# The diagonal mask of a causal attention, taken from 256 products on TensorE to 160 selects on GpSimd

## The chip, the cores and the metric

The kernel runs on one core of one Trainium2 chip. The metric is the device time of one execution in microseconds (us), the median of several. TensorE is PE in the rows (PEld is its weight load), VectorE is DVE, ScalarE is ACT, GpSimd is POOL, and SyncE, which issues most of the transfers, is SP.

## What is computed

One layer of a small language model: 4 sequences of 512 tokens and 256 channels. Token rows are gathered and a position table added; then attention with 16 heads of 16 channels, whose queries and keys pass through a latent of 32 with a rotation; then a mixture of 16 routed experts (4 for each token) and 2 shared ones.

```
q_lat = q @ q2l_w.T + q2l_b            # likewise k_lat, v_lat; then rotation of q_lat and k_lat
q_for_k = q_lat @ wqk_w.T + wqk_b
att = einsum('bhql,bhkl->bhqk', q_for_k, k_lat) * L ** (-0.5)
att = where(causal, att, -inf);  att = softmax(att)
y = einsum('bhqk,bhkl->bhql', att, v_lat) @ l2o_w.T + l2o_b
h = h + y @ cproj_w.T + cproj_b
h = h + moe(layernorm(h))              # top 4 of 16 experts, weights from sigmoid scores
```

## The kernel before

The attention runs over 16 groups g of four heads (0 to 3 are the first sequence, and so on). Each group has three kinds of tiles. **max** (11 tiles, PE L664, with a mask product L666) computes scores with queries on the partitions, and VectorE reduces each tile to row maxima (L947). **maxT** transposes these (L672); they are copied and a transfer puts them as row 97 of the stacked queries, `qstack`, so that the next product subtracts the maximum. **score** (10 units, PE L685) computes the scores anew with keys on the partitions, into one of three banks; ScalarE takes the exponential of the whole bank (L801) into one of ten slots of `probs`. **values** (four pieces j, in the order 0, 1, 3, 2; PE L702) multiplies the exponentials with the value rows into one bank, which ScalarE copies out (L808).

A score unit holds one or two tiles of up to 512 columns: units 0 to 3 one tile (key block 0 of a head, 512 columns), units 4 to 7 two tiles (384 and 128 columns), units 8 and 9 two tiles of 256. Each of the 16 tiles of a group has one 128x128 block on the diagonal, its first 128 columns. There the keys that come after the query must count nothing, and a second product adds -1e30 to them in the bank (L687, a bf16 identity times `mask_kq`, 128 columns): 16 in each group, 256 in all. `values` piece 0 needs units 0 to 3, pieces 1 and 3 need units 4 to 7, piece 2 needs units 8 and 9.

The order of the work is one list of pieces, written out by position within a group, that all engines walk in turn; each engine issues what the piece asks of it and skips the others. `max` of group g+1 and `score` of group g alternate; the piece (values, g, 0) stands after score unit 6, and (values, g, 1), (maxT, g+1), (values, g, 3), (values, g, 2) follow the last score. Between them lie the rest: rotations (`rope`, on PE L634, VectorE L928, then on GpSimd `rope_sum` L539 twice and `rope_parts` L546 twice in each of groups 0 to 11), norms (`stats`: GpSimd L517 and L519), `bias` (GpSimd L534, four in each sequence), routing on VectorE. In group 12 `place` works out (VectorE) where the first half's tokens go, and in groups 13 and 14 `scatter` issues 32 indirect transfers from GpSimd (L1272), in eight pieces of four. The normalisation of sequence 2's rows, in group 13, waits for the first 16 of them to land. In groups 14 and 15 `weights` splits the experts' weights: ScalarE casts (L1159), VectorE or GpSimd takes the remainder (L1163), and the transfer of the weights after next waits for that. The experts follow (L1370, L1429), then the last transfers.

Of the kernel before, what the change touches and what calls it, by code (L numbers as in the profile page):

```python
# [18 lines left out]
ALU = mybir.AluOpType  # L19
# [206 lines left out]
def build_program(nc, io):  # L226
# [4 lines left out]
    with ExitStack() as ctx:  # L231
        def sem(name):
            return ctx.enter_context(nc.semaphore(name))
# [68 lines left out]

        ident_b, mask_kq, mask_qk, before_me, all_ones = (masks[:, k, :] for k in range(5))
        not_first, thresholds, tile_index = parts["not_first"], parts["thresholds"], parts["tile_index"]
# [42 lines left out]
        mx_mm, mx_red, maxT_ready = sem("mx_mm"), sem("mx_red"), sem("maxT_ready")  # L347
        st_mm, st_exp = sem("st_mm"), sem("st_exp")
        val_ready, pv_mm = sem("val_ready"), sem("pv_mm")
# [202 lines left out]
        def pool_rope_parts(pool, u, x):  # L552
            if u >= EARLY_ROPES:
                rope_lo_part(pool, nc.gpsimd.tensor_tensor, u, x)

        def dve_embed(dve, b):
            if b == 0:
                embed(dve, nc.vector.tensor_tensor, b)
# [115 lines left out]
        def pe_score(pe, g, u):  # L674

            if u == 0:
                wait_maxrow(pe, g)
            if g == 0:
                pe.wait_ge(minus_ready, len(kstack))
            k = g * ST_UNITS + u  # L680
            if k >= 3:
                pe.wait_ge(st_exp, k - 2)
            bank = st_banks[k % 3]
            for h, j, col in ST_TILES[u]:
                nc.tensor.matmul(bank[:, col:col + T - P * j], kstack[g % NSTACK][:, h, j * P:(j + 1) * P],  # L685
                                 qstack[g % NSTACK][:, h, j * P:T], start=True, stop=False)
                mm = nc.tensor.matmul(bank[:, col:col + P], ident_b, mask_kq, start=False, stop=True)  # L687
            mm.then_inc(st_mm, 1)

        def pe_values(pe, g, j):  # L690

            pe.wait_ge(st_exp, ST_UNITS * g + 1 + max(WHERE[(h, j)][0] for h in range(GH)))
            if j == 0:
# [794 lines left out]
        def sp_combine(sp, t):  # L1488
# [6 lines left out]
            "pool": dict(embed=pool_embed, stats=pool_stats, bias=pool_bias, rope_sum=pool_rope_sum,  # L1495
                         rope_parts=pool_rope_parts, scatter=pool_scatter, weights=pool_weights, gather=pool_gather_y),
            "pe": dict(fold_values=pe_fold_values, fold_rest=pe_fold_rest, xT=pe_xT, rope=pe_rope, latq=pe_latq,
# [133 lines left out]
```

## Time and profile before

| | |
|---|---|
| median of 3 runs | 649.06 us (648.42 to 654.01) |
| the profiled execution | 652.25 us, its span 649.8 us |
| granted TensorE clock, mean | 0.891 of full speed |
| busy PE, DVE, ACT, POOL | 542.7 (84%), 416.6 (64%), 272.8 (42%), 263.5 us (41%) |
| L687, the mask products of score | 256, 59.5 us busy, 242 ns each |
| L685, the score products | 256, 92.4 us busy, 413 ns each |

The busy time of a product runs from its start to its modelled end, and products overlap; what one costs the engine is the distance from its start to the next start. The span (first to last instruction) is 2.45 us under the execution's own time.

### The profile page before, as it was taken

The numbers are of one execution on the slowest core, as the hardware profiler recorded it, in microseconds if no ns is written. First come the engines' busy times: TensorE is split into PE (matmuls) and PEld (weight loads), VectorE is DVE, ScalarE is ACT, GpSimd is POOL, SyncE is SP. The second block draws the span as 40 slices with busy tenths as digits, with TensorE's granted clock in tenths as the row PEclk, the third lists the DMA queues.
The fourth block names the chain that finished last, engine by engine and source line by source line (L and its number), as shares of the span: only waits on it lengthen the run. The fifth ranks groups of instructions, "written<-read, shape, count | busy, mean of one in ns | idle before, by whom it ended". The sixth has DMA issues, their size and how long they took to land.

```text
span 649.8 us, 11648 instructions
## 1 busy us (share of the span) xinstructions
PE 542.7 (84%) x3814; PEld 432.8 (67%) x3814; DVE 416.6 (64%) x913; ACT 272.8 (42%) x529; POOL 263.5 (41%) x253
## 2 busy tenths in 40 slices
PE   4678999989999799999888965798899999999300
PEld 3466666657776567766565534797899999999300
DVE  6876666766769767696864733558555557775442
ACT  2121344435444345434524445263466666654100
POOL 6834241452403414133277521330774044622573
PEclk9787899989999899999978568978899999999755
DMA  7278869786895877959596542242687578973242
GB/s 245 88 92 103 130 112 173 142 144 114 127 165 116 150 130 93 182 117 170 84 193 207 158 112 94 74 147 82 225 278 261 187 229 257 282 237 119 90 129 79
DMA packets 71895, 99.35 MB, mean 153 GB/s; under 512 B 8320, under 2 KB 51872, under 8 KB 71840
## 3 DMA queue, kind: packets, MB, share of 16 engines
q1 hardware_dynamic: 64928, 79.74, 56.0%
q0 software_dynamic: 6912, 18.88, 9.5%
q8 instruction: 33, 0.54, 0.4%
q14 instruction: 22, 0.18, 0.1%
HBM read 35.55 MB, written 37.75 MB: 113 GB/s over the span
## 4 chain that ended last, share of the span: by engine, by line
PE 58%; DVE 18%; POOL 7%; DMA 7%; issue 6%; ACT 2%; SPq 1%; POOLq 0%; DVEq 0%; ACTq 0%
PE bank L1370 13%; PE bank L1429 6%; PE bank L664 5%; PE bank L634 5%; PE bank L685 4%; PE bank L721 4%; PE bank L702 4%; PE bank L646 4%; DVE rowmax L947 4%; PE bank L1301 3%; DVE prod L928 3%; POOL xg_dram L1272 2%; PE bank L1390 2%; PE bank L666 2%; DMA qstack<-rowmaxT 2%
## 5 line engine op out<-in xcount | busy, mean ns | idle before, releaser
L947 DVE TENSOR_REDUCE rowmax<-bank 128x1 f32<-128x512 f32 (+3 forms) x176 | 108.2, 636 | 55.1 <-PE bank L666 54.5
L801 ACT ACTIVATE probs<-bank 128x512 f32<-128x512 f32 x160 | 93.2, 597 | 95.1 <-PE bank L687 93.6
L685 PE MATMUL bank<-qstack,kstack 97*128 97x512 f32 (+3 forms) x256 | 92.4, 413 | 8.8 <-DMA qstack<-rowmaxT 7.7
L664 PE MATMUL bank<-kstack,qstack 96*128 96x512 f32 (+3 forms) x256 | 94.7, 415 | 4.0 <-DVE rowmax L947 3.7
L539 POOL TENSOR_TENSOR prod<-prod 128x512 f32<-128x512 f32 x28 | 35.2, 1277 | 149.8 <-DVE prod L928 149.8
L1272 POOL DMA_INDIRECT xg_dram<-xrow,slot x64 | 64.4, 1006 | 57.0 <-DVE slot L1237 38.2
L1370 PE MATMUL bank<-wex,xb_hi 128*128 x384 | 73.1, 288 | 2.4 <-issue 2.1
L664 PEld LDWEIGHTS bank<-kstack,qstack 96*128 96x128 f32 x256 | 54.4, 215 | 22.5 <-DVE rowmax L947 15.2
L1384 DVE TENSOR_TENSOR hs<-bank,hs 128x256 f32<-128x256 f32 x64 | 27.1, 423 | 59.2 <-ACT hs L1379 59.2
L685 PEld LDWEIGHTS bank<-qstack,kstack 97*128 97x128 f32 x256 | 55.3, 216 | 13.0 <-DMA qstack<-rowmaxT 9.3
L1370 PEld LDWEIGHTS bank<-wex,xb_hi 128*128 128x128 f32 x384 | 60.7, 194 | 3.8 <-issue 3.5
L666 PE MATMUL bank<-masks 128*128 128x128 bf16 x256 | 60.6, 244 | 0.0
L687 PE MATMUL bank<-masks 128*128 128x128 bf16 x256 | 59.5, 242 | 0.0
L1471 POOL DMA_INDIRECT xn<-y_dram,slot x32 | 30.5, 953 | 70.8 <-issue 36.7
L1370 PE MATMUL bank<-wex,xb_lo 128*128 x192 | 54.8, 286 | 0.0
L1379 ACT ACTIVATE hs<-bank 128x256 f32<-128x256 f32 x64 | 24.6, 384 | 70.6 <-PE bank L1370 70.5
L702 PE MATMUL bank<-probs,val 128*32 128x256 f32 (+3 forms) x512 | 49.2, 485 | 5.2 <-ACT probs L801 5.2
L1321 DVE TENSOR_TENSOR xb_lo<-bank,xb_hi 128x512 fp32r<-128x512 f32 (+1 forms) x64 | 39.8, 621 | 13.7 <-ACT xb_hi L1313 13.6
L666 PEld LDWEIGHTS bank<-masks 128*128 128x128 bf16 x256 | 26.5, 103 | 23.5 <-issue 14.3
L1429 PE MATMUL bank<-wex,hidr_hi 128*128 x192 | 41.3, 308 | 0.0
L687 PEld LDWEIGHTS bank<-masks 128*128 128x128 bf16 x256 | 26.2, 102 | 22.2 <-issue 10.7
L1163 POOL TENSOR_TENSOR wex<-wstage,wex 128x768 fp32r<-128x768 f32 x11 | 20.0, 1821 | 45.7 <-ACT wex L1159 45.7
(187 smaller groups left out, 1284.5 us busy)
## 6 DMA issues: line engine op xcount, KB each, us to landing
xg_dram<-zrow SPq DMA_DIRECT2D x48, 256.0 KB, 9.0
xg<-xg_dram SPq DMA_DIRECT2D x48, 256.0 KB, 3.6
y_dram<-ysb SPq DMA_DIRECT2D x48, 256.0 KB, 3.5
qstack<-qlat_hi SPq DMA_DIRECT2D x32, 256.0 KB, 7.6
kstack<-krope_hi SPq DMA_DIRECT2D x64, 128.0 KB, 5.0
wstage<-in_experts SPq DMA_DIRECT2D x18, 384.0 KB, 3.5
qstack<-qlat_lo SPq DMA_DIRECT2D x16, 256.0 KB, 9.3
kstack<-krope_lo SPq DMA_DIRECT2D x32, 128.0 KB, 4.6
```

The source lines that it names most:

```text
L539: tt(prod[:, x, :], prod[:, x, :], prod[:, 3 - x, :], (ALU.subtract, ALU.add)[x]).then_inc(sum_roped, 1)
L664: nc.tensor.matmul(bank[:, col:col + width], qstack[g % NSTACK][0:96, h0 + h, i * P:(i + 1) * P], kstack[g % NSTACK][0:96, h0 + h, 0:width ...
L666: mm = nc.tensor.matmul(bank[:, col + i * P:col + width], ident_b, mask_qk, start=False, stop=True)
L685: nc.tensor.matmul(bank[:, col:col + T - P * j], kstack[g % NSTACK][:, h, j * P:(j + 1) * P], qstack[g % NSTACK][:, h, j * P:T], start=Tru ...
L687: mm = nc.tensor.matmul(bank[:, col:col + P], ident_b, mask_kq, start=False, stop=True)
L702: mm = nc.tensor.matmul(pv_bank[32 * h:32 * h + 32, j * P:T], val[:, j, g % NGB * GH + h, :], probs[:, (g * ST_UNITS + u) % P_SLOTS, col:c ...
L801: nc.scalar.activation(probs[:, k % P_SLOTS, :], st_banks[k % 3][:], ACT.Exp, scale=SCORE_SCALE).then_inc(st_exp, 1)
L947: nc.vector.tensor_reduce(rowmax[:, h0:h0 + heads, i], mx_banks[k % 2][:, 0:heads * width].rearrange("p (h w) -> p h w", h=heads), AX_X, A ...
L1272: nc.gpsimd.indirect_dma_start(out=xg_dram[c], out_offset=bass.IndirectOffsetOnAxis(ap=slot[:, j:j + 1], axis=0), in_=xrow[b % 2][:, t, :] ...
L1321: nc.vector.tensor_tensor(out, bank[:, 0:width], hi.bitcast(F32), ALU.subtract).then_inc(xb_lo, 1)
L1370: mm = nc.tensor.matmul(bank[:, k * GU:(k + 1) * GU], lhs, moving(n, k, first, offsets), start=(j == 0), stop=(j == len(terms) - 1))
L1429: mm = nc.tensor.matmul(out, lhs, moving(n, k, first, offsets_of[n]), start=(j == 0 and not (shared and k)), stop=(j == 2 and not (shared ...
```

## The change

The mask product leaves the score unit. The exponential is taken of unmasked scores, and a new piece function of GpSimd, called for each score unit, waits for that unit's exponential and writes zero into the part of the diagonal block where the key comes after the query, in place, with one select over one block (units 0 to 3) or two blocks (units 4 to 9). `values` waits for that instead of for the exponential.

```
-        ident_b, mask_kq, mask_qk, before_me, all_ones = (masks[:, k, :] for k in range(5))
+        ident_b, _, mask_qk, before_me, all_ones = (masks[:, k, :] for k in range(5))
...
+        def pool_score(pool, g, u):
+
+            k = g * ST_UNITS + u
+            pool.wait_ge(st_exp, k + 1)
+            cols = [col for _, _, col in ST_TILES[u]]
+            blocks = probs[:, k % P_SLOTS, :].rearrange("p (n w) -> p n w", w=P)
+            blocks = blocks[:, 0, :] if len(cols) == 1 else blocks[:, 0:cols[1] // P + 1:cols[1] // P, :]
+            nc.gpsimd.affine_select(out=blocks, in_=blocks, pattern=[[0, len(cols)], [1, P]][2 - len(cols):],
+                                    compare_op=ALU.is_ge, fill=0.0, base=0,
+                                    channel_multiplier=-1).then_inc(later_zeroed, 1)
...
             for h, j, col in ST_TILES[u]:
-                nc.tensor.matmul(bank[:, col:col + T - P * j], kstack[g % NSTACK][:, h, j * P:(j + 1) * P],
-                                 qstack[g % NSTACK][:, h, j * P:T], start=True, stop=False)
-                mm = nc.tensor.matmul(bank[:, col:col + P], ident_b, mask_kq, start=False, stop=True)
+                mm = nc.tensor.matmul(bank[:, col:col + T - P * j], kstack[g % NSTACK][:, h, j * P:(j + 1) * P],
+                                      qstack[g % NSTACK][:, h, j * P:T], start=True, stop=True)
             mm.then_inc(st_mm, 1)
 
         def pe_values(pe, g, j):
 
-            pe.wait_ge(st_exp, ST_UNITS * g + 1 + max(WHERE[(h, j)][0] for h in range(GH)))
+            pe.wait_ge(later_zeroed, ST_UNITS * g + 1 + max(WHERE[(h, j)][0] for h in range(GH)))
...
-                         rope_parts=pool_rope_parts, scatter=pool_scatter, weights=pool_weights, gather=pool_gather_y),
+                         rope_parts=pool_rope_parts, score=pool_score, scatter=pool_scatter, weights=pool_weights, gather=pool_gather_y),
```

TensorE at the end of a group, before: scores of units 8 and 9 (L685) with their masks, then the value pieces 1, 3 and 2 around the transpose of the maxima.

```order
L685 MATMUL bank<-qstack,kstack 128x256 [waits st_exp,minus_ready]
L687 MATMUL bank<-masks 128x128
L685 MATMUL bank<-qstack,kstack 128x256
L687 MATMUL bank<-masks 128x128
L702 MATMUL bank<-probs,val 32x384 [waits st_exp]
L702 MATMUL bank<-probs,val 32x384 x3
L672 MATMUL bank<-ident,rowmax 16x128 [waits mx_red,prod_ready]
L702 MATMUL bank<-probs,val 32x128 [waits st_exp]
```

And in the changed kernel, whose lines are numbered 10 or 11 higher there:

```order
L696 MATMUL bank<-qstack,kstack 128x256 [waits st_exp,minus_ready]
L696 MATMUL bank<-qstack,kstack 128x256
L712 MATMUL bank<-probs,val 32x384 [waits later_zeroed]
L712 MATMUL bank<-probs,val 32x384 x3
L683 MATMUL bank<-ident,rowmax 16x128 [waits mx_red,prod_ready]
L712 MATMUL bank<-probs,val 32x128 [waits later_zeroed]
```

The two masks are gone, and each value piece waits for GpSimd's semaphore.

GpSimd in groups 5 and 6, before: the sums and remainders of one rotation in each group, and a norm between.

```order
L539 TENSOR_TENSOR prod<-prod 128x512 [waits prod_ready] x2
L546 TENSOR_TENSOR krope_lo<-prod,krope_hi 128x512 [waits rope_hi,k_in1] x2
L517 TENSOR_SCALAR rstd<-meanvar 128x4 [waits xn_ready,ln_aggr]
L519 TENSOR_TENSOR rstd<-rstd,neghalf 128x4 [waits ln_eps]
L539 TENSOR_TENSOR prod<-prod 128x512 [waits prod_ready] x2
L546 TENSOR_TENSOR qrope_lo<-prod,qrope_hi 128x512 [waits rope_hi,filled] x2
```

The changed kernel, from the last remainder of group 5 to that of group 6:

```order
L546 TENSOR_TENSOR krope_lo<-prod,krope_hi 128x512 [waits rope_hi,k_in1]
L517 TENSOR_SCALAR rstd<-meanvar 128x4 [waits xn_ready,ln_aggr]
L519 TENSOR_TENSOR rstd<-rstd,neghalf 128x4 [waits ln_eps]
L563 AFFINE_SELECT probs<-probs 128x2x128 [waits st_exp] x4
L563 AFFINE_SELECT probs<-probs 128x128 [waits st_exp] x4
L563 AFFINE_SELECT probs<-probs 128x2x128 [waits st_exp]
L539 TENSOR_TENSOR prod<-prod 128x512 [waits prod_ready] x2
L563 AFFINE_SELECT probs<-probs 128x2x128 [waits st_exp] x3
L546 TENSOR_TENSOR qrope_lo<-prod,qrope_hi 128x512 [waits rope_hi,filled]
L563 AFFINE_SELECT probs<-probs 128x2x128 [waits st_exp] x2
L546 TENSOR_TENSOR qrope_lo<-prod,qrope_hi 128x512 [waits rope_hi,filled]
```

The selects of units 6 to 9 of group 5 stand behind the norm, those of units 5 to 7 of group 6 behind both sums, and those of units 8 and 9 behind a remainder.

GpSimd from the end of group 11 to group 15, before:

```order
L546 TENSOR_TENSOR krope_lo<-prod,krope_hi 128x512 [waits rope_hi,k_in1] x2
L1272 DMA xg_dram<-xrow,slot 6144x256 [waits zero_in0,slots_ready]
L1272 DMA xg_dram<-xrow,slot 6144x256 x15
L517 TENSOR_SCALAR rstd<-meanvar 128x4 [waits xn_ready,ln_aggr]
L519 TENSOR_TENSOR rstd<-rstd,neghalf 128x4 [waits ln_eps]
L1272 DMA xg_dram<-xrow,slot 6144x256 x16
L1163 TENSOR_TENSOR wex<-wstage,wex 128x768 [waits ex_hi] x7
```

The changed kernel in group 13:

```order
L1282 DMA xg_dram<-xrow,slot 6144x256 [waits zero_in0,slots_ready]
L1282 DMA xg_dram<-xrow,slot 6144x256 x3
L563 AFFINE_SELECT probs<-probs 128x128 [waits st_exp]
L1282 DMA xg_dram<-xrow,slot 6144x256 x4
L563 AFFINE_SELECT probs<-probs 128x128 [waits st_exp]
L1282 DMA xg_dram<-xrow,slot 6144x256 x4
L563 AFFINE_SELECT probs<-probs 128x128 [waits st_exp] x2
L1282 DMA xg_dram<-xrow,slot 6144x256 x4
L563 AFFINE_SELECT probs<-probs 128x2x128 [waits st_exp] x2
L517 TENSOR_SCALAR rstd<-meanvar 128x4 [waits xn_ready,ln_aggr]
L519 TENSOR_TENSOR rstd<-rstd,neghalf 128x4 [waits ln_eps]
L563 AFFINE_SELECT probs<-probs 128x2x128 [waits st_exp]
```

The 16 transfers that stood in a row have the selects of units 0 to 3 between them; four more transfers and then the selects of units 7 to 9 follow, and the selects of group 14 stand in the same way between the last twelve transfers.

## Rows read from the trace of the kernel before

**Rows 1.** Busy time by stretch: attention up to the scatter, and its last groups.
```profile
core 0: us, PE busy (x) PEld busy (x) DVE busy (x) ACT busy (x) POOL busy (x), PEclk, DMA share, GB/s
60.00:204.00 144.00, 138.08 (x955) 95.26 (x955) 100.88 (x195) 62.68 (x110) 49.64 (x44) 0.95 0.78 134
204.00:304.00 100.00, 93.82 (x681) 65.58 (x680) 75.89 (x170) 44.01 (x78) 30.81 (x28) 0.98 0.80 138
...
345.00:396.00 51.00, 39.30 (x200) 24.38 (x199) 22.82 (x58) 22.94 (x40) 23.62 (x19) 0.60 0.54 162
```

**Rows 2.** Timeline of PE at full clock (start, duration): rotation, scores with masks.
```profile
192.26 0.39 PE L634 MATMUL bank<-xT_hi,wlat_hi 128*128 128x512 f32 x1
192.48 0.40 PE L634 MATMUL bank<-xT_hi,wlat_lo 128*128 128x512 f32 x1
...
195.40 0.42 PE L685 MATMUL bank<-qstack,kstack 97*128 97x384 f32 x1
195.66 0.23 PE L687 MATMUL bank<-masks 128*128 128x128 bf16 x1
195.70 0.31 PE L685 MATMUL bank<-qstack,kstack 97*128 97x128 f32 x1
195.84 0.23 PE L687 MATMUL bank<-masks 128*128 128x128 bf16 x1
195.88 0.36 PE L664 MATMUL bank<-kstack,qstack 96*128 96x256 f32 x1
```

**Rows 3.** Groups of POOL's instructions: busy us, mean ns, then idle before.
```profile
L539 POOL TENSOR_TENSOR prod<-prod 128x512 f32<-128x512 f32 x28 | 35.2, 1277 | 149.8 <-DVE prod L928 149.8
L534 POOL TENSOR_TENSOR h_all<-h_all,consts 128x256 f32<-128x256 f32 x16 | 13.0, 839 | 3.5 <-DVE xn L909 3.5
L519 POOL TENSOR_TENSOR rstd<-rstd,neghalf 128x4 f32<-128x4 f32 x8 | 8.4, 1044 | 0.7
L504 POOL MEMSET zrow<- 128x256 f32 x1 | 0.3, 312 | 0.0
```

**Rows 4.** Timeline of POOL and ACT, end of group 6.
```profile
196.37 2.51 POOL L539 TENSOR_TENSOR prod<-prod 128x512 f32<-128x512 f32 x2 [17.11 <-DVE prod L928]
200.46 1.33 POOL L546 TENSOR_TENSOR qrope_lo<-prod,qrope_hi 128x512 fp32r<-128x512 f32 x1 [1.57 <-ACT qrope_hi L785]
203.11 0.58 ACT L808 COPY pvs<-bank 128x512 f32<-128x512 f32 x1 [1.07 <-PE bank L702]
```

**Rows 5.** Timeline of POOL and ACT, second half of group 5.
```profile
170.58 2.54 POOL L539 TENSOR_TENSOR prod<-prod 128x512 f32<-128x512 f32 x2 [5.45 <-DVE prod L928]
174.86 1.27 POOL L546 TENSOR_TENSOR krope_lo<-prod,krope_hi 128x512 fp32r<-128x512 f32 x1 [1.74 <-ACT krope_hi L785]
176.67 1.27 POOL L546 TENSOR_TENSOR krope_lo<-prod,krope_hi 128x512 fp32r<-128x512 f32 x1 [0.54 <-ACT krope_hi L785]
182.06 0.58 ACT L808 COPY pvs<-bank 128x512 f32<-128x512 f32 x1 [1.21 <-PE bank L702]
```

**Rows 6.** The chain that ended last, scatters one and two, the sixteenth's landing, the maxima.
```profile
318.96 1.55 POOL xg_dram L1272
...
320.81 0.96 POOL xg_dram L1272
...
338.52 4.37 DMA xg_dram<-xrow,slot
...
344.91 5.19 DMA qstack<-rowmaxT
```

**Rows 7.** Timeline of ACT and PE, groups 13 and 14: first exponential, piece 1, copy, piece 0.
```profile
328.53 0.60 ACT L801 ACTIVATE probs<-bank 128x512 f32<-128x512 f32 x1 [3.91 <-PE bank L687]
342.75 0.85 PE L702 MATMUL bank<-probs,val 128*32 128x384 f32 x8
344.66 0.58 ACT L808 COPY pvs<-bank 128x512 f32<-128x512 f32 x1 [1.21 <-PE bank L702]
363.90 1.94 PE L702 MATMUL bank<-probs,val 128*32 128x512 f32 x8
```

More of the change, by code:

```diff
@@ L347, in build_program @@
         mx_mm, mx_red, maxT_ready = sem("mx_mm"), sem("mx_red"), sem("maxT_ready")
-        st_mm, st_exp = sem("st_mm"), sem("st_exp")
+        st_mm, st_exp, later_zeroed = sem("st_mm"), sem("st_exp"), sem("later_zeroed")
         val_ready, pv_mm = sem("val_ready"), sem("pv_mm")
```

## The prediction

> **What bounds the kernel now.** The busy times by stretch come first [rows 1]. From 60 to 304 us, groups 0 to 11, TensorE is busy 231.9 of 244 us, VectorE 176.8, ScalarE 106.7, GpSimd 80.5. TensorE sets the pace there and GpSimd is two thirds idle. From 345 to 396 us this no longer holds: TensorE is busy 39.3 of 51 us, and that at a granted clock of 0.60. The chain that ended last says what bounds that end: it runs through the scatters on GpSimd, the landing of the sixteenth, and then the transfer of the row maxima [rows 6]. The timeline of TensorE gives what a mask costs, that of GpSimd what its new work meets. So a change that takes from TensorE and gives to GpSimd can win before 304 us, and can only lose where GpSimd already stands in the chain.
>
> **What is removed.** The mask's own mean, 242 ns, is no price, since products overlap. From start to start a tile of 384 columns with its mask takes 195.70 - 195.40 = 0.30 us, and one of 128 with its mask 0.18 [rows 2]. Without a mask between, 512 columns take 0.22 to 0.23 us [rows 2], so 384 take some 0.17: the mask costs 0.13. The 0.04 us from the mask to its successor are only a part of it; the rest is that the product behind the short mask starts slowly. I take 0.12 us for each mask, since the shortest tile has less to give: 16 x 0.12 = 1.9 us a group, 256 x 0.12 = 31 us in all. That is the most that TensorE can get at full clock.
>
> **What a select costs.** The trace before has none. The nearest rows [rows 3] are a memset of 256 columns, 0.31 us, which only writes, and sums of two operands, 0.84 us for 256 columns and 1.28 for 512, which read twice. A select reads once, compares and writes: for 256 elements (two blocks) I take 0.65 us, between them and nearer the sum because of the comparison; for one block 0.42, as some 0.2 us are paid at any length. The bounds are 0.35 us, just above the memset, and 1.0 us for two blocks, since four elements of a power took 1.04 [rows 3]: on this engine the body can cost more than the elements. By the Trainium skill (GPSIMD Engine Reference, section 3.1, Elementwise) the best one-operand loop takes 1.8 cycles an element at 1.2 GHz, an estimate of 0.38 us for 256; the sum by that would be the low one, worked out below from 0.35. No row here shows a one-operand pass of that length. A group has four selects of one block and six of two: 4 x 0.42 + 6 x 0.65 = 5.6 us. GpSimd has room for that on average. The question is the latency, as the engine works in order.
>
> **Even groups (0, 2, ... 10).** In group 6 VectorE releases the two sums at 196.37 us [rows 4]; that release comes late, and what follows on GpSimd is now a queue: both sums 2.51, the selects of units 5, 6 and 7 (1.95), one remainder 1.28, the selects of units 8 and 9 (1.30). That ends at 203.4. Value piece 2, its four products and the hand-over to ScalarE take 0.6 more, so the copy that ended the group at 203.11 [rows 4] comes at 204.0. Over the six even groups the distance from sums to copy is 6.4 to 7.1 us, mean 6.7, against 7.64 now: +0.9. The anchor itself comes 0.5 earlier, four masks of units 0 to 3. Net +0.4 each, +2.4 in all: the 1.9 us of the masks are gone.
>
> **Odd groups.** In group 5 the sums start at 170.58 [rows 5]. With the selects of units 2 and 3 the engine is free at 174.0; the first remainder waits for ScalarE until 174.86 and ends at 176.1; units 4 and 5 to 177.4; the second remainder, ready at 176.67 [rows 5], to 178.7; the norm's two instructions (1.26) to 180.0; units 6 to 9 (2.6) to 182.6; with 0.6 the copy comes at 183.2 instead of 182.06 [rows 5]. Less 0.2 for the anchor, +0.9. The same count for groups 1, 3, 7, 9 and 11 gives +1.6, +3.0 (embedding and bias stand between the selects), 0.0, +0.9 and +2.2. Sum of the odd ones +8.6. Group 12 has no rotation and gains some 1.3. Together +9.7. TensorE waited 12.1 us for others between 60 and 304 us [rows 1]; a third of that, 4 us, should vanish under the new waits. **Groups 0 to 12: +6 us.** A later value piece also holds pv_out and the next group's exponentials on ScalarE, which wait for the same slots; these are already counted, since TensorE waits first. The maxima's transpose stands between pieces 1 and 3, so a late unit 7 delays the next group's first score too.
>
> **The scatter (groups 13, 14).** Here GpSimd issues 32 transfers, one every 1.27 us, from 318.96 us on [rows 6], and the selects stand between them. The first four end at 324, but the select of unit 0 waits for an exponential that ends at 329.1 [rows 7], and with it the other 28 transfers wait; that release is the cost of a queue in order. Then: select 0.42, four transfers 5.1, select, four, two selects, four: 346.4; selects of units 4 and 5, norm 1.3, unit 6: 349.7; four transfers: 354.9; unit 7: 355.6. Value piece 1 of group 13 started at 342.75 [rows 7]; now it cannot before 355.6: **+12.9**. The sixteenth transfer is issued 7 us later too, but its landing, which the maxima's transfer awaited [rows 6], comes before that and adds nothing. In group 14 a transfer of maxima that took 5.2 us [rows 6] gives a little back, TensorE starts some 11.5 us late, and the remaining twelve transfers with their selects end at 375.1, when piece 0 (363.90 before [rows 7]) is due at 375.4: hidden, barely. At the half clock of this stretch the masks that are gone would free 1.9 to 4 us, but the chain is then on GpSimd and on the weights' loop of transfer, cast and remainder, whose remainder on GpSimd is 12 us later as well. At the end the selects of units 7 to 9 of group 15 stand behind a remainder of 1.8 us: +1.5. **Groups 13 to 15: +13 us.** What follows, experts and last transfers, keeps its length and moves along.
>
> **The sum.** 652.25 + 6 + 13 = 671 for the profiled execution, which was 3.2 us above its median of 649.06; so **668 us**, 2.9% slower.
>
> **Rivals.** (1) The select is cheap, 0.35 us for two blocks and 0.25 for one. Even groups: 2.51 + 1.28 + 5 x 0.35 + 0.6 = 6.1 against 6.7, with the anchor -1.1; odd groups -0.2 on average; with group 12 -9 us. The scatter loses 2.5 of its 13: +10.5. Together +1.5: **651 us**, no difference. For it: the copy-like body. Against it: every GpSimd row with operands is far dearer. Chance 0.17.
> (2) The waits are absorbed as well and TensorE keeps its gain in the thirteen full-clock groups: -1.9 x 13 = -25, scatter +8: **632 us**, the only way to faster. It needs GpSimd to be ahead of TensorE at every group's end, against rows 4 and 5. Chance 0.06.
> (3) The select is dear, 1.0 us for two blocks, 0.6 for one. Even groups +2.2 each, 13; odd 21; less 4: +29, scatter and end +17: **695 us**. It decides from some 0.85 us on. Chance 0.15.
> (4) The clock falls. The granted clock is 0.95 to 0.98 up to 304 us, where TensorE hardly rests, and 0.60 behind the waits of group 13 and 14 [rows 1]. Now it rests 1 to 2 us at each group's end. If half of the thirteen groups lose 3 us of products to the half clock, half of that time is added again, 7 x 1.5 = 10 us: **678 us**. The Trainium skill (TensorE: Matmul & The Clock Gate, Part 1) has the clock throttled by default and released by activity; the trace agrees for the stretches up to 304 us, but from 345 us on the clock stayed low on average although TensorE was busy for three quarters of the time. Chance 0.12.
> That the change does something else is out: the program has 160 selects and 256 products fewer. The forecast keeps 0.50.
>
> **How the numbers follow.** A measurement of this kernel tells about 1% from nothing. Faster by over 1% is rival 2 with a bit of rival 1: 0.07. Within 1% is most of rival 1 and the low edge of the forecast: 0.17. Slower by over 1% is the rest, 0.76. The range takes in rival 1 and nearly all of rival 3 and leaves out rival 2: 648 to 694 us. Its ends are those of the select's price.
>
> **What would show it.** In the profile after: the selects' mean time, the one number all hangs on; TensorE's idle time at the value products, put down to GpSimd's selects, 1 to 3 us a group, where before there is none of that kind; in group 13 a gap of 8 us or more ahead of piece 1, behind a scatter; an exponential that holds the scatters; score tiles of 384 columns at 0.17 us apart. The forecast is wrong if the selects take under 0.4 us, if the copies that end groups 0 to 12 come no closer or further apart than before (16 to 24 us), or if the gap of group 13 is absent.

## The result, and the profile after

The changed kernel takes **667.49 us** (median; 666.08 to 671.12), the kernel before beside it 649.16 (648.42 to 654.01): a ratio of **1.030** (95% interval 1.026 to 1.034), slower by 18.3 us on the medians. The forecast was 668. Its profiled execution took 666.81 us with a span of 664.9, against 652.25 and 649.8 before. The total was met; how it comes about is another matter.

By stretch (busy us and instructions of PE, PEld, DVE, ACT, POOL, then TensorE's clock, DMA share, GB/s), after, in the stretches of [rows 1]:

```profile
60.00:204.00 144.00, 125.04 (x819) 85.11 (x818) 99.82 (x187) 61.46 (x110) 73.65 (x114) 0.94 0.79 134
204.00:304.00 100.00, 88.15 (x572) 59.47 (x572) 76.48 (x165) 42.09 (x75) 43.75 (x71) 0.92 0.76 127
345.00:396.00 51.00, 31.64 (x173) 18.60 (x174) 23.13 (x55) 18.82 (x32) 35.64 (x48) 0.65 0.51 158
```

From 60 to 304 us TensorE is busy 213.2 us instead of 231.9, GpSimd 117.4 instead of 80.5. The 18.7 us that TensorE no longer works became waiting, not time. (The windows stand still while the program moves, so they hold a little less of it after than before.)

What the removed mask was worth on TensorE, and what the select costs on GpSimd: two lines of TensorE's timeline at full clock, then the costliest groups of the page, then the selects of that stretch by shape.

```profile
196.90 0.48 PE L696 MATMUL bank<-qstack,kstack 97*128 97x384 f32 x2
197.22 0.28 PE L675 MATMUL bank<-kstack,qstack 96*128 96x128 f32 x1
```
```profile
L563 POOL TENSOR_SCALAR_AFFINE_SELECT probs<-probs 128x256 f32<-128x256 f32 (+1 forms) x160 | 59.9, 388 | 144.4 <-ACT probs L811 144.1
...
L712 PE MATMUL bank<-probs,val 128*32 128x256 f32 (+3 forms) x512 | 56.1, 540 | 36.9 <-POOL probs L563 36.5
```
```profile
L563 POOL TENSOR_SCALAR_AFFINE_SELECT probs<-probs 128x256 f32<-128x256 f32 x66 | 25.9, 415 | 30.0 <-ACT probs L811 30.0
L563 POOL TENSOR_SCALAR_AFFINE_SELECT probs<-probs 128x128 f32<-128x128 f32 x48 | 14.0, 292 | 89.7 <-ACT probs L811 89.7
```

The two score tiles of 384 and 128 columns that took 0.30 + 0.18 = 0.48 us with their masks [rows 2] take 197.22 - 196.90 = 0.32 us together: 0.16 for two masks, less than the 0.24 of the forecast. A select of two blocks takes 0.42 us and one of a single block 0.29, not 0.65 and 0.42. TensorE waits 36.5 us at the value products for the selects, a wait that did not exist.

The best measure of where the time goes is the copy that ends each group. After minus before, in us, from the two timelines of ScalarE (groups 0 to 15):

```
group    0    1    2    3    4    5    6    7    8    9   10   11   12   13    14    15
late  -1.0 -1.0 -1.1 +2.3  0.0 -0.7 +2.9 +4.4 +2.6 +1.9 +5.5 +6.2 +7.0 +18.5 +16.4 +14.9
```

Three jumps stand out: +3.4 in group 3, +3.6 each in groups 6 and 10, and +11.5 in group 13. All that follows the attention keeps its length: the table ends at +14.9, and the two spans differ by 15.1. These are differences of two single executions, and that of the kernel before stood 3.2 us above its median, so the medians show 3 us more than the table; no row says where those lie. A single group can also move without a change to it: run 2 below alters nothing ahead of group 13, and its copies still fall 1.6 us behind in group 10.

**Group 3** is what the forecast saw. GpSimd, then TensorE:

```profile
134.13 2.33 POOL L494 TENSOR_TENSOR h_all<-h_all,pos_enc 128x1024 f32<-128x1024 f32 x1
136.43 1.40 POOL L534 TENSOR_TENSOR h_all<-h_all,consts 128x256 f32<-128x256 f32 x2
137.78 0.41 POOL L563 TENSOR_SCALAR_AFFINE_SELECT probs<-probs 128x256 f32<-128x256 f32 x1
```
```profile
138.24 1.51 PE L712 MATMUL bank<-probs,val 128*32 128x384 f32 x8 [5.87 <-POOL probs L563]
```

The select of 0.41 us stands behind 3.7 us of embedding and bias, and the value piece waits 5.87 us for it.

**Group 6** is not. TensorE first, then GpSimd, then VectorE over the same 5 us:

```profile
199.03 0.85 PE L712 MATMUL bank<-probs,val 128*32 128x384 f32 x8 [0.38 <-POOL probs L563]
204.12 0.37 PE L683 MATMUL bank<-ident,rowmax 128*16 128x128 f32 x1 [4.23 <-DVE rowmax L957]
```
```profile
198.95 1.28 POOL L546 TENSOR_TENSOR qrope_lo<-prod,qrope_hi 128x512 fp32r<-128x512 f32 x1
200.17 0.77 POOL L563 TENSOR_SCALAR_AFFINE_SELECT probs<-probs 128x256 f32<-128x256 f32 x2
200.91 1.27 POOL L546 TENSOR_TENSOR qrope_lo<-prod,qrope_hi 128x512 fp32r<-128x512 f32 x1
```
```profile
199.04 1.21 DVE L1030 TENSOR_TENSOR rt<-rt 128x16 f32<-128x16 f32 x1
...
200.94 1.31 DVE L1040 TENSOR_TENSOR rt<-rt 128x64 f32<-128x64 f32 x1
...
202.69 1.28 DVE L957 TENSOR_REDUCE rowmax<-bank 128x2 f32<-128x512 f32 x2
```

The selects are on time here: the piece waits 0.38 us. TensorE stands 4.23 us for VectorE's last row maxima, which stand behind routing steps of 16 and 64 columns that take 1.2 and 1.3 us. Before, the same two steps took a sixth of that or less, and the row maxima began 2.1 us earlier:

```profile
199.34 0.17 DVE L1020 TENSOR_TENSOR rt<-rt 128x16 f32<-128x16 f32 x1
...
199.91 0.22 DVE L1030 TENSOR_TENSOR rt<-rt 128x64 f32<-128x64 f32 x1
...
200.56 1.28 DVE L947 TENSOR_REDUCE rowmax<-bank 128x2 f32<-128x512 f32 x2
```

Each long step of VectorE begins beside an instruction of GpSimd and ends with it: 199.04 to 200.25 beside the remainder of 198.95 to 200.23, 200.94 to 202.25 beside that of 200.91 to 202.18. The Trainium skill (SBUF — State Buffer, section "SBUF: two separate sides") says that VectorE with two operands in SBUF and GpSimd lock one pair of ports for a whole instruction, and the other is blocked; the trace agrees, with 1.21 us for a step of 0.17. The two instructions of GpSimd are the rotation's remainders, not selects. The kernel before has them too, but there the first begins at 200.46 [rows 4], when both steps are over. The selects stretch some shorter steps as well: three of 16 columns take 0.31 to 0.44 us beside them.

**Group 13**, GpSimd and then TensorE:

```profile
335.79 0.29 POOL L563 TENSOR_SCALAR_AFFINE_SELECT probs<-probs 128x128 f32<-128x128 f32 x1 [1.90 <-ACT probs L811]
...
358.44 0.96 POOL L1282 DMA_INDIRECT xg_dram<-xrow,slot  x1 [0.30 <-issue]
359.41 1.12 POOL L563 TENSOR_SCALAR_AFFINE_SELECT probs<-probs 128x256 f32<-128x256 f32 x3
```
```profile
359.88 1.51 PE L712 MATMUL bank<-probs,val 128*32 128x384 f32 x8 [7.06 <-POOL probs L563]
```

The value piece starts behind the twentieth scatter and the select of unit 7, at 359.88 instead of 342.75 [rows 7]; 7.0 of these 17.1 us were already lost by the end of group 12. The chain that ended last then runs over the experts' weights (start, us):

```profile
378.50 1.79 POOL wex L1173
380.36 3.13 DMA wstage<-in_experts
```

This remainder on GpSimd began at 363.50 before, so it is 15.0 us late and the end with it.

### The profile page after: what moved, and what is told of

Its sections match the earlier page's. It is cut to its first block, busy times and chain, and to the rows that moved or that the text cites. A ratio compares the mean times of both kernels' runs of the same rounds, so it can differ in the third digit from the quotient of the medians.

```text
span 664.9 us, 11297 instructions
## 1 busy us (share of the span) xinstructions
PE 523.3 (79%) x3558; PEld 412.4 (62%) x3558; DVE 422.5 (64%) x913; ACT 271.3 (41%) x529; POOL 318.9 (48%) x413
## 4 chain that ended last, share of the span: by engine, by line
PE 50%; DVE 19%; POOL 17%; issue 6%; DMA 4%; ACT 2%; POOLq 0%; DVEq 0%; SPq 0%; ACTq 0%
PE bank L1380 13%; PE bank L1439 6%; PE bank L645 6%; DVE prod L938 4%; PE bank L657 4%; DVE rowmax L957 4%; PE bank L712 4%; POOL xg_dram L1282 3%; PE bank L731 3%; PE bank L675 3%; PE bank L1311 3%; POOL probs L563 3%; POOL prod L539 2%; PE bank L1400 2%; POOL xn L1481 2%
## 5 line engine op out<-in xcount | busy, mean ns | idle before, releaser
L563 POOL TENSOR_SCALAR_AFFINE_SELECT probs<-probs 128x256 f32<-128x256 f32 (+1 forms) x160 | 59.9, 388 | 144.4 <-ACT probs L811 144.1
L675 PE MATMUL bank<-kstack,qstack 96*128 96x512 f32 (+3 forms) x256 | 92.2, 405 | 9.0 <-DVE rowmax L957 8.8
L712 PE MATMUL bank<-probs,val 128*32 128x256 f32 (+3 forms) x512 | 56.1, 540 | 36.9 <-POOL probs L563 36.5
L1282 POOL DMA_INDIRECT xg_dram<-xrow,slot x64 | 62.8, 981 | 40.4 <-DVE slot L1247 22.1
L696 PE MATMUL bank<-qstack,kstack 97*128 97x512 f32 (+3 forms) x256 | 76.3, 370 | 3.6 <-DMA qstack<-rowmaxT 2.0
L677 PE MATMUL bank<-masks 128*128 128x128 bf16 x256 | 61.3, 246 | 0.0
L696 PEld LDWEIGHTS bank<-qstack,kstack 97*128 97x128 f32 x256 | 44.9, 209 | 8.8 <-ACT probs L811 3.2
L677 PEld LDWEIGHTS bank<-masks 128*128 128x128 bf16 x256 | 26.8, 105 | 29.1 <-issue 22.4
L712 PEld LDWEIGHTS bank<-probs,val 128*32 128x32 f32 x512 | 12.9, 124 | 48.0 <-POOL probs L563 43.4
L1380 PEld LDWEIGHTS bank<-wex,xb_lo 128*128 128x128 f32 x192 | 38.0, 198 | 0.0
```

The lines of the kernel that those rows point to most:

```text
L563: nc.gpsimd.affine_select(out=blocks, in_=blocks, pattern=[[0, len(cols)], [1, P]][2 - len(cols):], compare_op=ALU.is_ge, fill=0.0, base=0 ...
L675: nc.tensor.matmul(bank[:, col:col + width], qstack[g % NSTACK][0:96, h0 + h, i * P:(i + 1) * P], kstack[g % NSTACK][0:96, h0 + h, 0:width ...
L677: mm = nc.tensor.matmul(bank[:, col + i * P:col + width], ident_b, mask_qk, start=False, stop=True)
L696: mm = nc.tensor.matmul(bank[:, col:col + T - P * j], kstack[g % NSTACK][:, h, j * P:(j + 1) * P], qstack[g % NSTACK][:, h, j * P:T], star ...
L712: mm = nc.tensor.matmul(pv_bank[32 * h:32 * h + 32, j * P:T], val[:, j, g % NGB * GH + h, :], probs[:, (g * ST_UNITS + u) % P_SLOTS, col:c ...
L1282: nc.gpsimd.indirect_dma_start(out=xg_dram[c], out_offset=bass.IndirectOffsetOnAxis(ap=slot[:, j:j + 1], axis=0), in_=xrow[b % 2][:, t, :] ...
```

## The experiments

The table of late copies suggests the first theory, that of the forecast: two losses that add up, one over groups 0 to 12 from the queue on GpSimd, one of the scatter. The profile adds a part to it: in groups 6 and 10 it is the routing on VectorE that GpSimd holds. The rivals are that TensorE's clock does the damage (it falls after these waits), and that the masks' time was never worth anything. The "copies" below are those of the table: where a group's copy comes in a run's profiled execution, against that of the kernel before. The ratio of each run is against runs of the kernel before on the same chip; their medians are 650.16 for the first four, 649.65 for the next four, 650.08 for the last four, with single runs from 643.9 to 654.8.

**1 and 2. Each half alone.** A tuple says which groups have selects; the others keep mask and wait as before.

```
+SELECTED = tuple(range(13))        # second run: (13, 14, 15)
 pool_score:   +  if g not in SELECTED: return
 pe_score:     +  if g not in SELECTED: mm = nc.tensor.matmul(bank[:, col:col + P], ident_b, mask_kq, ...)
 pe_values:    +  else: pe.wait_ge(st_exp, ST_UNITS * g + 1 + last)
```

> Selects in groups 0 to 12 only; groups 13 to 15 keep the mask products and their value pieces wait for the exponential. Theory A (two separate losses: some 7 us up to group 12, where the copies that end the groups are later than before, and some 11 us in groups 13 to 15 behind the scatters): 649 + 7 = 656 us. Theory B (the scatters are the whole loss; what is late before them is caught up later in any case): 649 us.

> Selects in groups 13 to 15 only, masks before. Theory A: 649 + 11 = 660 us, with the gap ahead of value piece 1 of group 13 as in the changed kernel. Theory B: 667 us, all of the loss. If the groups before were the whole loss it would be 649 us.

Measured: selects in groups 0 to 12 alone 657.89 us, ratio 1.010 (1.007 to 1.014); in groups 13 to 15 alone 657.83, ratio 1.012 (1.010 to 1.014). 7.7 + 7.7 = 15.4 of the 18.3 us: **two losses, nearly independent and of one size**; each of the three figures can be off by 1 to 2 us, so the missing 2.9 say nothing. In the second kernel the copies are 1.5 us late at group 12, then +13.2, +10.7, +9.1: the same jump of 11.7 in group 13 as in the full change, of which two groups give back 4.

**3. Without the two routing groups.**

```
-SELECTED = tuple(range(13))
+SELECTED = tuple(g for g in range(13) if g not in (6, 10))
```

> Selects in groups 0 to 12 without 6 and 10, the two that hold most of the routing of a sequence on VectorE. Theory A1 (in groups 6 and 10 the routing's two-operand steps on VectorE are held up while GpSimd works, the last row maxima come late, and each group loses 3.6 us): 656 - 7 = 649 us. Rival A2 (each even group loses some 0.4 to 1 us to the queue on GpSimd, as the prediction had it, and 6 and 10 are no different): 654 to 655 us.

Measured: 652.62 us, ratio 1.005 (1.002 to 1.007), **5.3 us less than the first run**, for two groups of thirteen. The reading is TensorE's wait for the row maxima in group 6, first in the kernel with all thirteen and then in this one:

```profile
207.26 0.37 PE L686 MATMUL bank<-ident,rowmax 128*16 128x128 f32 x1 [4.23 <-DVE rowmax L966]
```
```profile
202.09 0.27 PE L686 MATMUL bank<-ident,rowmax 128*16 128x128 f32 x1 [0.32 <-DVE rowmax L966]
```

4.23 us have become 0.32. Groups 3, 11 and 12 still lose 3.4, 2.5 and 1.0 us. So the loss of groups 0 to 12 is mostly two groups in which VectorE is held, and beside them the queue of group 3.

**4. Only the groups without a long queue.** Left out of the selects are 3 (embedding), 6 and 10 (routing), 7, 11 and 12, and the scatter's.

```
+SELECTED = (0, 1, 2, 4, 5, 8, 9)
```

> Selects in groups 0, 1, 2, 4, 5, 8 and 9 only, where GpSimd has neither embedding, bias nor scatters to do and VectorE no long routing. Theory A1: these groups keep part of what their 112 masks cost TensorE (0.9 us at group 0, some 0.7 to 1.9 in the others): 649 - 4 = 645 us. Rival: the gains seen in groups 4, 5, 8 and 9 were only the making up of what groups 3 and 7 had lost: 649 us, no difference.

Measured over ten runs: **645.20 us, ratio 0.994** (0.991 to 0.998), faster than both kernels. It is the best version that I found, though the gain is some 5 us of the 13 that 112 masks at 0.12 us would be, and single runs of the two kernels overlap (643.2 to 651.3 us here, 644.8 to 652.4 before). Its windows show TensorE busy and at full clock where the changed kernel rests (first line 60 to 304 us, then the end of group 6 and of group 10); behind it the same three of the kernel before and of the changed kernel.

```profile
60.00:304.00 244.00, 226.28 (x1547) 157.00 (x1546) 178.53 (x367) 107.68 (x191) 104.40 (x142) 0.96 0.81 138
200.00:214.00 14.00, 13.28 (x96) 8.64 (x92) 13.83 (x37) 5.46 (x10) 6.56 (x7) 1.00 0.70 95
284.00:300.00 16.00, 15.95 (x123) 10.87 (x121) 12.49 (x30) 7.28 (x14) 5.07 (x4) 1.00 0.97 162
```
```profile
60.00:304.00 244.00, 231.91 (x1635) 160.84 (x1635) 176.76 (x364) 106.69 (x188) 80.46 (x72) 0.96 0.79 135
200.00:214.00 14.00, 13.27 (x97) 8.25 (x96) 13.76 (x40) 5.31 (x10) 6.10 (x6) 1.00 0.59 80
284.00:300.00 16.00, 14.30 (x105) 9.04 (x104) 13.64 (x34) 6.39 (x13) 5.97 (x6) 1.00 0.70 95
```
```profile
60.00:304.00 244.00, 213.19 (x1391) 144.58 (x1390) 176.30 (x351) 103.56 (x185) 117.40 (x185) 0.93 0.78 131
200.00:214.00 14.00, 9.88 (x49) 6.24 (x49) 10.65 (x26) 2.37 (x5) 2.75 (x6) 0.76 0.50 71
284.00:300.00 16.00, 11.18 (x61) 6.59 (x59) 12.06 (x27) 4.26 (x9) 4.61 (x9) 0.79 0.46 65
```

**5. No masks and no selects.** What is all that TensorE can get, with GpSimd left alone? This kernel leaves the later keys of the diagonal blocks in the sums, so it computes another attention.

```
-                mm = nc.tensor.matmul(bank[:, col:col + P], ident_b, mask_kq, start=False, stop=True)
```

> Neither mask products nor selects: the later keys of the diagonal blocks are counted, so this computes another attention; it shows what the 256 products cost in place, with nothing put on GpSimd. Theory T (TensorE keeps the 0.12 us of each): 1.9 us in each of groups 0 to 12, 649 - 25 = 624 us. Theory V (VectorE's row maxima and rotations are next in line and give TensorE some 0.8 us a group at most): 649 - 12 = 637 us.

Measured over ten runs: **648.33 us, ratio 0.998** (0.996 to 1.001). Both figures that I had expected, 624 and 637, fell. All 256 masks together, at 0.12 us each 31 us of TensorE, are worth 1.3 us, and by the interval no more than 2.4. The copies tell how: 2.6, 3.5, 4.4, 3.6, 4.5 and 6.2 us early through group 5, then 2.7 and 1.2 at groups 6 and 7, 3.5 at group 9, nothing at group 10. Up to group 5 a group gains about 1 us, and group 5, where TensorE has no gap at all, 1.7 us; by group 10 it is all given back. (This execution, of 645.34 us, is the fastest of its ten and ends 6.4 us ahead of that of the kernel before, which was a long one: 3 of these are won in group 13 and 3 behind the attention, and nothing here explains them.) Group 6 of this kernel, TensorE and then two of VectorE's steps:

```profile
198.49 0.37 PE L672 MATMUL bank<-ident,rowmax 128*16 128x128 f32 x1 [3.44 <-DVE rowmax L946]
```
```profile
192.46 1.14 DVE L1015 TENSOR_TENSOR rt<-rt 128x16 f32<-128x16 f32 x1
...
194.36 1.30 DVE L1029 TENSOR_TENSOR rt<-rt 128x64 f32<-128x64 f32 x1
```

TensorE arrives 3.4 us before the row maxima are there. VectorE has the same work, some of its steps now fall on GpSimd's rotation, and a faster TensorE only waits for it. From 60 to 304 us TensorE's waits for row maxima add up to 19.4 us, where they were 8.0. **Without a single select, groups 6 and 10 take 24.5 us each from copy to copy, as in the changed kernel (24.6) and not as before (21.1).** So it does not need the selects to move the routing onto the rotation: the masks' absence does it.

**6. The selects beside the masks.** The opposite of the last: masks and TensorE's waits stay as before, and GpSimd does all 160 selects on a buffer that nobody reads.

```
+        scratch = sb(att, "scratch", [P, 2 * P])
+    pool_score: pool.wait_ge(st_exp, k + 1)
+                nc.gpsimd.affine_select(out=blocks, in_=blocks, ...)   # blocks of scratch
```

> Masks stay on TensorE and value pieces wait for the exponential as before; GpSimd does the 160 selects all the same, on a buffer of its own that nobody reads. So the queue on GpSimd and its hold on VectorE are there, the wait of the value products is not. Theory A1 (VectorE's two-operand steps are held up in the routing of groups 6 and 10): these two end 2 to 4 us later, and the scatters that come later delay the norm of sequence 2 by some 5 us: 660 us. Rival W (the loss is the value products' wait for the select and nothing else): 649 us, or 654 with the scatters.

Measured: 663.49 us (658.77 to 664.29), ratio 1.022 (1.017 to 1.026). **No value product waits for a select, and still 13.8 of the 18.3 us are lost.** Its profiled execution is the fastest of its five and shows some 7 to 10 of these: the copies win 3.2 us in groups 3 and 4, lose 2.5 in group 6, stand level (+0.3) at group 13 and jump by 8.8 in group 14. What comes late there is the norm of the second sequence, whose two instructions on GpSimd stand between scatters; VectorE, then TensorE:

```profile
348.70 1.63 DVE L923 TENSOR_SCALAR xrow<-h_all,meanvar,rstd 128x256 f32<-128x256 f32 x4 [5.83 <-POOL rstd L521]
```
```profile
356.16 0.80 PE L699 MATMUL bank<-qstack,kstack 97*128 97x512 f32 x1 [3.20 <-DMA qstack<-rowmaxT]
```

TensorE waits 4.62 us for that norm, then 3.2 us for the maxima's transfer behind it, and the first remainder of the weights comes at 373.63 instead of 363.50. So in this stretch the wait at value piece 1 is one of several paths of about the same length, all through GpSimd's queue. In group 6 TensorE waits 1.8 us for the row maxima here instead of 0.3, with all its masks in place: the selects alone also set VectorE back, by less than the missing masks do. (The other 4 us by which the median lies above this execution are in no trace.)

**7. Routing later.** The first experiment with two of VectorE's routing pieces put later. The one that matters held four steps of 64 columns ahead of the last row maxima and now stands behind them; the piece before it, of 32 and 16 columns, stays where it was.

```
-enumerate((0.35, 0.65, 0.72, 0.93, 0.99))
+enumerate((0.35, 0.65, 0.93, 0.96, 0.99))
```

> The kernel with selects in groups 0 to 12, and the second, third and fourth routing pieces of groups 2, 6, 10 and 14 moved behind the last row maxima on VectorE (places 0.72, 0.93, 0.99 become 0.93, 0.96, 0.99). Theory A1 (a held-up routing step matters because the last row maxima, and so the transpose of the maxima and the value pieces behind it, queue behind it): 658 - 5 = 653 us. Rival (the select itself or the rotation's sums make these groups late): 658 us.

Measured over ten runs: 654.32 us, ratio 1.006 (1.003 to 1.009), **3.6 less than the first run** with the same selects. Group 6 loses 2.4 instead of 5.2 us and group 10 wins 0.6 instead of losing 3.6, of which group 11 takes back 1.7. TensorE in group 6, to be held against the 4.23 of above:

```profile
206.74 0.27 PE L686 MATMUL bank<-ident,rowmax 128*16 128x128 f32 x1 [2.07 <-DVE rowmax L966]
```

That is the held routing steps, seen from a second side: the selects are all there, only the order on VectorE differs. The intervals of the two ratios overlap a little, so it is the halved wait in the trace that makes the case.

**8. The scatter's order.** The second experiment with the first sixteen scatters in a row and the next four behind the group's last select.

```
-extras += [(0.01 + 0.15 * k, ("scatter", 0, k)) for k in range(NT)]
-extras += [(0.80, ("scatter", 0, 4))]
+extras += [(0.01, ("scatter", 0, k)) for k in range(NT)]
+extras += [(1.00, ("scatter", 0, 4))]
```

> The kernel with selects in groups 13 to 15; the first 16 scatters stand in a row again ahead of group 13's first select, and the next four behind its last select. Theory S (four scatters wait for an exponential and the selects of units 7 to 9 for twenty scatters; that is the gap of 11 us): the gap falls to 1 to 3 us and the time to 658 - 7 = 651 us. Rival (GpSimd simply has more to do there, in whatever order, and what group 13 wins group 14 loses): 657 us.

Measured: 657.49 us, ratio 1.011 (1.006 to 1.017), as without it. Group 13 loses 5.0 instead of 11.7 us, group 14 then 3.4 where it had won 2.5, as TensorE waits there instead:

```profile
372.21 1.94 PE L721 MATMUL bank<-probs,val 128*32 128x512 f32 x8 [7.06 <-POOL probs L566]
```

**The order moves the wait and not the end.** The reading that is left is that the amount of GpSimd's work from the first scatter on counts; no run varies it.

**9. Bare but for groups 6 and 10.** Run 5 with its masks put back in two groups, to see what the clock does; the other groups go without, as there.

```
+                if g in (6, 10):
+                    mm = nc.tensor.matmul(bank[:, col:col + P], ident_b, mask_kq, start=False, stop=True)
```

> As the kernel with neither masks nor selects (another attention is computed), but groups 6 and 10 keep their mask products. Theory C (in these two VectorE's routing sets the end, so without masks TensorE only waits longer for the row maxima, its clock falls at the start of the next group, and that takes back what the other groups won): with the masks kept there the clock holds and the time is 648 - 5 = 643 us or less. Rival (the clock's fall in groups 7 and 11 has another cause, or costs nothing): 648 us or, if those masks cost something themselves, 650.

Measured over ten runs: 646.07 us, ratio 0.995 (0.992 to 0.997), by the medians 2.3 us less than the kernel without masks, on another chip whose runs of the kernel before are alike (650.08 and 649.65). 32 products more, and if anything less time: the intervals of the two ratios, 0.996 to 1.001 and 0.992 to 0.997, just overlap. The ends of groups 6 and 10, without masks and then with these two groups' masks:

```profile
200.00:214.00 14.00, 13.58 (x71) 8.93 (x67) 11.28 (x28) 5.91 (x11) 4.77 (x5) 0.82 0.94 123
284.00:300.00 16.00, 14.47 (x77) 8.83 (x77) 12.07 (x28) 6.12 (x11) 4.97 (x4) 0.80 0.84 112
```
```profile
200.00:214.00 14.00, 12.91 (x80) 8.41 (x72) 13.90 (x36) 6.05 (x12) 6.72 (x7) 1.00 0.79 103
284.00:300.00 16.00, 14.03 (x85) 8.52 (x86) 12.87 (x35) 6.93 (x13) 5.33 (x5) 0.96 0.86 127
```

The clock is 1.00 and 0.96 instead of 0.82 and 0.80. That fits the rival of the clock, but the masks also move VectorE's steps against GpSimd's: TensorE waits 0.3 us for the row maxima in group 6 instead of 3.44. Group 6 is no shorter for it, 25.2 us from copy to copy; its own clock is 0.86, where it was 1.00 before and 0.96 in run 5.

**10. The clock alone.** The first experiment with 32 products that nobody reads in TensorE's wait at the ends of groups 6 and 10, ahead of the transpose of the next group's maxima.

```
+            if g in (7, 11):
+                for _ in range(32):
+                    nc.tensor.matmul(bank[:, P:2 * P], ident_b, mask_qk, start=True, stop=True)
```

> The kernel with selects in groups 0 to 12, plus 32 products of 128 bf16 columns, whose result nobody reads, on TensorE ahead of the transpose of the maxima at the ends of groups 6 and 10, where it waits some 4 us. Theory C (half of the loss of these groups is the clock, which falls after the wait): the clock stays up and the time falls from 658 to 652 us. Rival D (only VectorE's lateness counts): 658 us, or a little more for the filler.

Measured: 657.31 us, ratio 1.013 (1.008 to 1.019), against 657.89 without the filler: nothing. The filler did raise the clock, from 0.76 and 0.79 to the last but two column of these two lines, yet the wait for VectorE that it fills stayed (the last line; the 32 products of 1.96 us took up the rest of it):

```profile
200.00:214.00 14.00, 11.73 (x89) 7.84 (x89) 11.85 (x26) 3.74 (x8) 4.20 (x8) 0.88 0.45 64
284.00:300.00 16.00, 13.15 (x112) 9.11 (x111) 14.66 (x34) 5.54 (x10) 7.77 (x13) 1.00 0.45 68
```
```profile
201.02 1.96 PE L687 MATMUL bank<-masks 128*128 128x128 bf16 x32
204.72 0.28 PE L689 MATMUL bank<-ident,rowmax 128*16 128x128 f32 x1 [1.74 <-DVE rowmax L969]
```

The clock is therefore not worth the 6 us that this theory gave it. An effect of up to some 3 us would not be seen in so few runs, and the two profiled executions do differ: groups 6, 7, 10 and 11 lose 5.1 us with the filler and 11.2 without it, though that execution was the longest of its five. Nor is the clock free: in run 2, whose program is that of before up to group 12, group 10 took 22.65 us at a granted clock of 0.92 instead of 21.05 at 1.00, with the same waits. What the masks of run 9 win by stays open: the clock, or where VectorE's steps fall.

**11 and 12. The best of both?** Run 4 with the later routing, and the same with groups 6 and 10 added to the selects.

```
 SELECTED = (0, 1, 2, 4, 5, 8, 9)           # second run: (0, 1, 2, 4, 5, 6, 8, 9, 10)
-enumerate((0.35, 0.65, 0.72, 0.93, 0.99))
+enumerate((0.35, 0.65, 0.93, 0.96, 0.99))
```

> Selects in groups 0, 1, 2, 4, 5, 8 and 9, and the routing pieces moved behind the last row maxima. If moving the routing helps where masks stay too: 645 - 2 = 643 us. If it only repairs what selects break in groups 6 and 10, or delays the routing's end: 645 to 648 us.

> The same with groups 6 and 10 among those with selects. If the moved routing takes away all that made these two groups dear: 2 us below the seven groups, 641 us. If VectorE or the clock still bounds them: 2 to 4 us above, 647 us.

Measured over twelve runs each: 650.82 us, ratio 1.002 (0.999 to 1.005), and 649.50, ratio 0.999 (0.996 to 1.002). With the routing moved, adding the two routing groups costs nothing more (-1.3 us by the medians, within what can be told), as the theory has it. But the move itself costs 5.6 us where those groups have their masks: by the copies 2.3 us in group 7, 1.2 in 10 and 1.3 in 11. Run 4 stays the best.

## Why the prediction was right, and where it was not

**The total** was right, 668 for 667.5, and so was the side. Of its working, some steps held, and some made errors that cancelled; that the sum came within 1 us is luck. By the forecast's own sign, selects under 0.4 us, it is wrong: their mean is 0.388.

**"TensorE sets the pace there"** failed, and it is the step that matters. The forecast took 232 of 244 us busy to mean that a product less is time won, up to 31 us. Run 5 takes away all masks and adds nothing: 1.3 us. Up to group 5 TensorE does lead, by 1 us a group. In group 6 it then stands 3.4 us for VectorE, with its routing and row maxima, which had been in line just behind it; from 60 to 304 us such waits grow from 8.0 to 19.4 us. The granted clock falls too in that run, from 0.96 to 0.93, and its share is not told apart. Rival 2, that TensorE keeps its gain, was 632 us; with no select at all the kernel takes 648. The forecast got round this error only because it let GpSimd eat the gain anyway.

**The mask's price** of 0.12 us was a little high where it can be read: 0.16 us for a pair, and in group 5 of run 5, where TensorE has no gap, 1.7 us for 16, or 0.11 each. What a mask costs TensorE was right; what it is worth to the kernel was not.

**The select's price** was wrong: 0.42 and 0.29 us instead of 0.65 and 0.42. The trace's nearest row, the memset of 0.31 us [rows 3], would have been the better neighbour than the sums. The Trainium skill (GPSIMD Engine Reference, section 3.1) had led to an estimate of 0.38 us for two blocks; the measured 0.42 agrees with it. By the forecast's own arithmetic such a select lies a quarter of the way from rival 1 to the forecast: some 655 us, under 1% slower. So something unforeseen cost about as much as the selects were priced too high.

**Groups 0 to 12, +6 us**, were +7.0, but by other groups. Predicted were +0.4 for each even group and +0.9, +1.6, +3.0, 0.0, +0.9 and +2.2 for groups 5, 1, 3, 7, 9 and 11. Group 3 came as worked out (+3.4, with the embedding and bias between two selects). Groups 0, 1, 2, 4, 5, 8 and 9 won 0 to 2.3 us each, since the select is short; groups 7, 11 and 12 lost 1.5, 0.7 and 0.8. Groups 6 and 10 lost 3.6 each instead of 0.4. **The missing step** is that a long instruction of GpSimd holds VectorE's steps with two operands in SBUF, and through them the last row maxima, and that the change moves the one onto the other. Run 3 (5.3 us for leaving two groups out) and run 7 (the wait halved by moving routing steps alone) show that these steps matter. The trace shows what holds the two longest: the rotation's remainders, work that GpSimd always had. And run 5 shows that taking the masks away is enough for it, 3.5 us in each of the two groups with no select anywhere, while run 6 shows a smaller hold by the selects alone. The forecast had looked at who waits for GpSimd by semaphore, and not at who shares its way to memory.

**"The landing of the sixteenth adds nothing"** and **groups 13 to 15, +13 us.** The jump of group 13 was +11.5 for a forecast +12.9, the gap ahead of piece 1 was 7.1 us behind a scatter, and the piece started 10.1 us late on top of the 7.0 of before. Two groups then gave back 3.6, so the stretch costs 7.9 us by its end, 7.7 in run 2, and not 13: that term is mis-sized. The exponential does hold the scatters, but for 1.9 us only; in run 2 it is 4.8, near the forecast's 5.1. The difference is that in the changed kernel the first scatter is late itself, 328.74 instead of 318.96 us, behind group 12's last selects. And the wait of the value piece is not the only cause: without it, in run 6, the norm and the maxima's transfer come late and cost 8.8 us in group 14. The forecast took these to be hidden; they are as long as the path it followed. The order of scatters and selects doesn't matter (run 8).

**Rival 4, the clock.** It does fall, to 0.76 and 0.79 at the ends of groups 6 and 10 where it was 1.00 and 1.00; over 60 to 304 us it is 0.93 against 0.96. But run 10 lifts it to 0.88 and 1.00 and wins nothing measurable by the medians. That leaves no room for half of the loss in the two groups where it fell most; a few us may be the clock's, as group 10 of run 2 lost 1.6 at a clock of 0.92 with nothing else changed.

## What to carry to other kernels

A busy share of 95% says that an engine works all the time, not that its time is worth anything: take the work away with nothing in its place and time that first; here 256 products gone were worth 1.3 us of 650, because another engine was close behind. Before work is moved to an idle engine, read stage by stage what stands in its queue (long sums, transfers at 1.3 us each) and which engine shares its port, and count small steps of that engine as if they could last one whole instruction of the other, wherever the change shifts the two against each other. Such a change is best made group by group: with selects in the seven groups where GpSimd's queue is short and no routing runs, the same edit that costs 3.0% wins 0.6%.

## What the runs showed of the hardware that was not expected

- A VectorE step of 16 or 64 columns with both operands in SBUF takes 0.17 to 0.22 us alone and 1.2 to 1.3 us when it meets a GpSimd instruction of 1.28 us.
- TensorE with fewer products can run at a lower clock: 0.82 and 0.80 at the ends of groups 6 and 10 without any mask, 1.00 and 0.96 with the masks of these two groups.
- The granted clock of a stretch can differ between executions of the same instructions: group 10 had 1.00 in the kernel before and 0.92 in run 2, and took 21.05 and 22.65 us.
- A GpSimd select on 256 elements a partition takes 0.41 us, one on 128 elements 0.29: from the two, an estimate of 0.17 us paid once and 0.96 ns an element.
